# Two-layer gated cross-attention and mixture of experts on one core: gathers issued inside the routing, output biases loaded in the dense pass, and the order of the attention rows changed

## The chip, the cores and the metric

The kernel runs on one core of one Trainium2 chip. The metric is device microseconds of one execution. PE is TensorE (PEld its weight loads), DVE is VectorE, ACT is ScalarE, POOL is GpSimd, SP is SyncE, which issues most DMAs.

## The reference

2 x 1024 tokens of 256 numbers go through four residual steps: cross-attention to 77 context tokens (16 heads of 16), mixture of experts (15 routed experts, top 3, and a shared expert of 1,024 hidden units), cross-attention again (without output projection), mixture of experts (8 experts, top 2).

```python
x = x + tanh(g_xattn[0]) * L0_xattn(layernorm(x), ctx, ctx, mask, Wq, bq, Wk, bk, Wv, bv, Wo, bo)
x = x + tanh(g_ffn[0])   * L0_ffn(layernorm(x), sW1, sb1, sW2, sb2, rW1, rb1, rW2, rb2, gW, gb)
x = x + tanh(g_xattn[1]) * L1_xattn(layernorm(x), ctx, mask, q_w, q_b, k_w, k_b, v_w, v_b)
x = x + tanh(g_ffn[1])   * L1_ffn(layernorm(x), Wg, bg, W1, b1, W2, b2)
# L0_ffn(x): shared_expert(x) + sum over top 3 of softmax(x gW + gb)_e * expert_e(x) + x
# L1_ffn(x): sum over top 2 of renormalised softmax((x Wg + bg) / 5)_e * expert_e(x)
# expert(x): gelu(x W1 + b1) W2 + b2
```

## The kernel before

Tokens are taken in 16 tiles (NT) of 128 rows (P). The residual stream lives on chip in `x_all`. Each layer runs four blocks, one after another, and at the end of a block all engines wait for each other: attention (`attention`), routing (`route`), experts (`experts`), weighted sum of the expert rows (`combine`). Inside a block each engine runs its own list, written out by hand and ordered by semaphores.

**Attention** is a software pipeline over steps n from -3. In step n PE computes the scores of tile n+1 (L534), turns the probabilities of tile n in three rounds (L548), makes queries of tile n+2 (L565), turns the normalised input `xn` of tile n+3 (L579) and the normalised output rows `rows_n` of tile n-OUT (L584), in the first layer projects tile n-1 (L589), adds routing logits (L600) and sums values over keys (L607). OUT is 3 in the first layer and 2 in the second. L579 and L584 write one bank and signal together.
- POOL in a step: the pow that makes 1/sigma of the updated tile n-UPD (L505; UPD is 2 in the first layer, 1 in the second), which waits for DVE's variance (L672); then `xn` of tile n+3 (L510), in the first layer an output bias added to x (L514); there also `based` (L520, L522).
- DVE in a step: residual, sums and normalisation of heads, `maxima` of the scores (L699), `keep_mean` (L671, L672; ahead of the maxima in the first layer, behind them in the second), `shift` (L703), `rows_out` (L688), `columns_low` (L694, waits for ACT's L643), `weight_low` (L710, waits for ACT's L647).
- ACT: exp (L618), copies of the turned probabilities (L623 to L627), queries, xn, xt (L635 to L643) and the high half of one piece of expert weights (`weight_high` in effect, L647).
- SP: one piece of expert weights (512 KB) a step into a ring of two (L490), once `weight_low` of two pieces before is done, and `rows_n` to the DRAM tensor `rows_normalised` (L494).

Expert weights are kept as two f16 numbers (high and low part, scaled by 16), so every product is three.

**Routing** sorts the (token, expert) pairs into slots of 128 rows with counting matmuls and comparisons on DVE. Its last instruction that matters for the experts is `row_of_slot` (L974). In the first layer PE meanwhile runs a dense pass (`Dense`) over the shared expert: 32 steps of a hidden product (L1365), Gelu (L1403), split in high and low (L1410 ACT, L1433 POOL), output product (L1378), with the remaining 18 weight pieces through a ring of `STAGES` = 4 (L1351, L1417 ACT, L1449 DVE). DVE ends it with `keep` (L1440). In the second layer there is no such pass.

**Experts** runs over 62 slot tiles in the first layer and 39 in the second: a gather of 128 rows from DRAM by POOL (L1037) four tiles ahead, transpose (L1059), hidden product (L1068), bias (L1153), Gelu (L1117), transpose (L1077), output product (L1086), bias (L1170), scatter by POOL (L1042). POOL issues the first four gathers when the block begins. In the first layer SP loads a row of hidden biases per tile (L1024) and, after the first, the output biases of all experts (L1026, 1,920 KB) into `xt_all`, which the dense pass reads until its last hidden product.

Of the kernel before, what the change touches and what calls it, by code (L numbers as in the profile page):

```python
# [31 lines left out]
P = 128  # L32
D = 256
# [58 lines left out]
GROUPS = NT // GROUP  # L92

# [13 lines left out]
class Build:  # L107
# [323 lines left out]
    def attention(self, L):  # L431
# [7 lines left out]
        with ExitStack() as tmp:  # L439
# [210 lines left out]
            def _(dve):  # L650
# [62 lines left out]
                for n in steps:  # L713
                    if out_proj:
# [49 lines left out]

    def route(self, L):
# [8 lines left out]
        logits, gate = self.logits[:, :, 0:E], self.gate[:, :, 0:K]  # L774
        with ExitStack() as tmp:
# [34 lines left out]
            number_i = sb("number_i", [P, R], I32)  # L810
            ps_route = psb("ps_route", [P, 512])
            ps_tot, ps_rank, ps_found = ps_route[:, 0:E], ps_route[:, E:E + NT * E], ps_route[:, E + NT * E:E + NT * E + 2 * R]
            q = {n: sem("q_" + n) for n in ("shifted", "exp", "mask", "counted", "iota", "step", "tile_hit", "place_hit", "token_part", "pairs", "hit")}
            dense = Dense(self, tmp, sem, q["pairs"]) if shared else None
# [3 lines left out]
            with nc.Block() as block:  # L818
# [6 lines left out]
                def _(pool):  # L825
# [62 lines left out]
                def _(dve):  # L888
# [85 lines left out]
                    step(v.tensor_tensor(self.row_of_slot[:, 0:R], tok_f[:], found[:, 0, :], ALU.add))  # L974
# [4 lines left out]
    def experts(self, L):  # L979
# [7 lines left out]
        XB = 4  # L987
# [545 lines left out]
```

## Time and profile before

| | us |
|---|---|
| median of 3 runs | 925.74 |
| lowest, highest | 922.28, 929.65 |
| the profiled execution's own time | 922.94 |
| its span, first to last instruction | 921.2 |
| mean granted TensorE clock | 0.917 of full |
| busy: PE, DVE, ACT, POOL | 767.8, 579.7, 408.1, 356.1 |

Times in the rows are microseconds from the start of the span; "[2.08 <-POOL l_xn L510]" says that the engine was idle 2.08 us before the instruction and what released it. The clock is the share of full speed that TensorE was granted; 1.00 is 2.4 GHz and 0.50 is 1.2 GHz. In the view by stretches each busy time is followed by its count of instructions.

### The profile page before, as it was taken

What the parts mean: (1) busy time and instruction counts of PE and PEld (TensorE: products, weight loads), DVE (VectorE), ACT (ScalarE), POOL (GpSimd) and SP (SyncE); (2) the same over time, 40 slices, a digit from 0 to 9 for tenths busy, and PEclk for the clock granted to TensorE, in tenths of its full rate; (3) what the DMA queues carried; (4) which work ended last, traced back from release to release, by engine and by line L of the source; (5) the groups of instructions that cost most, each with busy time, mean ns of one, the idle gap of its engine ahead of it and who ended that gap; (6) DMA issues with size and microseconds to landing.
All of it is one profiled execution on the core that took longest, in us unless ns stands there. A gap on an engine that the chain in (4) does not pass through costs nothing. (4 is left out here: it accounts for less than half of the span.)

```text
span 921.2 us, 17197 instructions
## 1 busy us (share of the span) xinstructions
PE 767.8 (83%) x5328; PEld 589.8 (64%) x5328; DVE 579.7 (63%) x1207; ACT 408.1 (44%) x832; POOL 356.1 (39%) x403
## 2 busy tenths in 40 slices
PE   4599998699994999999996795878887429999956
PEld 3487777566662777777774684667766316777735
DVE  2677778699733666666663453666666666666633
ACT  2165665376661444444443232545444114444414
POOL 2524553445442555655562003121111044555520
PEclk9999999899997999999998777997888659999988
DMA  5112222242315554555552721112112301222218
GB/s 154 49 47 86 86 69 77 62 151 92 116 47 177 154 161 162 161 161 160 157 163 90 219 68 46 52 59 85 59 58 85 156 29 59 82 81 81 82 40 274
DMA packets 53344, 96.59 MB, mean 105 GB/s; under 512 B 9382, under 2 KB 32298, under 8 KB 53132
## 3 DMA queue, kind: packets, MB, share of 16 engines
q1 hardware_dynamic: 43564, 69.00, 24.1%
q0 software_dynamic: 9696, 26.49, 8.5%
q8 instruction: 50, 0.82, 0.4%
q14 instruction: 34, 0.28, 0.1%
HBM read 75.88 MB, written 19.58 MB: 104 GB/s over the span
## 5 line engine op out<-in xcount | busy, mean ns | idle before, releaser
L1042 POOL DMA_INDIRECT expert_rows_out<-l_e_y,dest_of_slot x101 | 99.7, 987 | 125.9 <-DVE l_e_y L1170 125.9
L1086 PE MATMUL l_e_ps_y<-weights,l_e_hh 128*128 x808 | 137.9, 273 | 0.4 <-DVE l_e_hl L1161 0.4
L1068 PE MATMUL l_e_ps_h<-weights,l_e_xh 128*128 x404 | 122.7, 386 | 2.2 <-DVE l_e_h_pre L1153 2.0
L1123 ACT CAST l_e_hh<-l_e_ps_t 128x512 f16<-128x512 f32 x101 | 59.2, 586 | 137.6 <-PE l_e_ps_t L1077 137.6
L1037 POOL DMA_INDIRECT l_e_xin<-rows_normalised,row_of_slot x101 | 98.2, 973 | 47.2 <-issue 35.3
L1086 PE MATMUL l_e_ps_y<-weights,l_e_hl 128*128 x404 | 110.1, 273 | 0.0
L505 POOL TENSOR_TENSOR rstd<-rstd,neg_half 128x1 f32<-128x1 f32 x32 | 18.5, 578 | 196.6 <-DVE rstd L672 196.6
L607 PE MATMUL l_ps_ta<-l_vals,weights 128*128 128x102 f32 (+1 forms) x640 | 93.8, 312 | 0.0
L1161 DVE TENSOR_TENSOR l_e_hl<-l_e_ps_t,l_e_hh 128x512 f16<-128x512 f32 x101 | 69.9, 692 | 32.7 <-ACT l_e_hh L1123 32.7
L607 PEld LDWEIGHTS l_ps_ta<-l_vals,weights 128*128 128x128 f32 (+1 forms) x640 | 89.8, 226 | 0.2
L1086 PEld LDWEIGHTS l_e_ps_y<-weights,l_e_hh 128*128 128x128 f16 x808 | 79.1, 98 | 9.0 <-issue 0.9
L1068 PE MATMUL l_e_ps_h<-weights,l_e_xl 128*128 x202 | 77.7, 385 | 0.0
L1111 ACT CAST l_e_xh<-l_e_ps_x 128x256 f16<-128x256 f32 x101 | 37.6, 372 | 71.1 <-PE l_e_ps_x L1059 71.1
L1117 ACT ACTIVATE l_e_h<-l_e_h_pre 128x512 f32<-128x512 f32 x101 | 63.9, 633 | 5.1 <-DVE l_e_h_pre L1153 5.1
L1077 PEld LDWEIGHTS l_e_ps_t<-ident,l_e_h 128*128 128x128 f32 x404 | 50.4, 141 | 19.8 <-ACT l_e_h L1117 0.9
L1153 DVE SCALAR_TENSOR_TENSOR l_e_h_pre<-l_e_ps_h,l_e_b 128x512 f32<-128x512 f32 x62 | 42.9, 692 | 31.3 <-PE l_e_ps_h L1068 31.3
L1433 POOL TENSOR_TENSOR d_hl<-d_h,d_hh 128x512 f16<-128x512 f32 x32 | 44.0, 1376 | 47.9 <-ACT d_hh L1410 47.9
L699 DVE TENSOR_REDUCE l_smax<-l_ps_s 128x16 f32<-128x1232 f32 x32 | 45.9, 1435 | 25.4 <-PE l_ps_s L534 25.0
L1258 PE MATMUL l_c_ps_mix<-weights,l_c_diag 128*128 128x256 f32 x160 | 42.6, 435 | 22.4 <-DMA weights<-expert_rows_out 22.4
L1143 DVE TENSOR_TENSOR l_e_xl<-l_e_ps_x,l_e_xh 128x256 f16<-128x256 f32 x101 | 42.9, 425 | 28.8 <-ACT l_e_xh L1111 22.1
L1077 PE MATMUL l_e_ps_t<-ident,l_e_h 128*128 128x128 f32 x404 | 60.6, 273 | 0.4 <-DVE l_e_hl L1161 0.4
L1068 PEld LDWEIGHTS l_e_ps_h<-weights,l_e_xh 128*128 128x128 f16 x404 | 39.8, 98 | 30.4 <-issue 5.6
(204 smaller groups left out, 1540.3 us busy)
## 6 DMA issues: line engine op xcount, KB each, us to landing
weights<-in_weights SPq DMA_DIRECT2D x32, 512.0 KB, 4.1
l_e_b<-in_biases SPq DMA_DIRECT2D x62, 256.0 KB, 3.4
d_stage<-in_weights SPq DMA_DIRECT2D x18, 512.0 KB, 4.4
weights<-expert_rows_out SPq DMA_DIRECT2D x16, 384.0 KB, 5.4
rows_normalised<-l_rows_n SPq DMA_DIRECT2D x32, 128.0 KB, 1.7
weights<-expert_rows_out SPq DMA_DIRECT2D x16, 256.0 KB, 3.9
weights<-in_biases SPq DMA_DIRECT2D x1, 3072.0 KB, 11.0
x_all<-in_x SPq DMA_DIRECT2D x4, 512.0 KB, 7.1
```

The lines of the kernel that those rows point to most:

```text
L607: mm = nc.tensor.matmul(ps_av[:, w0:w0 + VW, :].rearrange("p h e -> p (h e)"), probs_t[0:chunk_rows(c), c, :], vals[0:chunk_rows(c), n // ...
L699: nc.vector.tensor_reduce(smax[:, a % 2], scores, AX_X, ALU.max).then_inc(smax_done, 1)
L1037: nc.gpsimd.indirect_dma_start(xin[:, a % XB, :], None, self.xd, bass.IndirectOffsetOnAxis(ap=self.row_of_slot[:, a:a + 1], axis=0)).then_ ...
L1042: nc.gpsimd.indirect_dma_start(self.yg, bass.IndirectOffsetOnAxis(ap=self.dest_of_slot[:, c:c + 1], axis=0), y[:, c % 2, :], None).then_in ...
L1068: mm = nc.tensor.matmul(ps_h[:], part[:, t % 2, c, :], weight(t, w, c * HID, HID), start=(c == 0 and part is xh and w == 0), stop=(c == DC ...
L1077: mm = nc.tensor.transpose(ps_t[:, c * P:(c + 1) * P], h[:, t % 2, c * P:(c + 1) * P], self.ident[:])
L1086: mm = nc.tensor.matmul(ps_y[:, t % 2, 0:D], part[:, t % 2, c, :], weight(t, w, DC * HID + c * D, D), start=(c == 0 and part is hh and w = ...
L1117: nc.scalar.activation(h[:, t % 2, :], h_pre[:], ACT.Gelu).then_inc(h_ready, 1)
L1123: nc.scalar.copy(hh[:, t % 2].rearrange("p c t -> p (c t)"), ps_t[:]).then_inc(hh_ready, 1)
L1143: nc.vector.tensor_tensor(xl[:, t % 2].rearrange("p c t -> p (c t)"), ps_x[:, t % 2, 0:D], xh[:, t % 2].rearrange("p c t -> p (c t)"), ALU ...
L1161: nc.vector.tensor_tensor(hl[:, t % 2].rearrange("p c t -> p (c t)"), ps_t[:], hh[:, t % 2].rearrange("p c t -> p (c t)"), ALU.subtract).t ...
L1433: self.nc.gpsimd.tensor_tensor(self.hl[:, i % self.HB, :], self.h[:, i % 2, :], self.hh[:, i % self.HB, :], ALU.subtract).then_inc(self.hl ...
```

## The change

- Attention, POOL: `xn` of tile n+3 and the bias come first in a step and the pow last; in the second layer POOL also makes `rows_n` (before: DVE), between the two.
- Attention, DVE: in the first layer `rows_out` moves ahead of `maxima`; `weight_low` handles the piece of step n-1 in place of n and stands ahead of `columns_low`.
- Routing: the input buffers `xin` of the experts are allocated by `route`, and POOL issues the first four gathers in it: in the first layer one behind each of its last four `d_hl`, in the second behind its comparisons. The first waits for `row_of_slot` (`rows_known`). To make room, `STAGES` is 3.
- The output biases are loaded by SP in the dense pass, once its last hidden product is done.
- In the second layer's routing ACT ends with a Gelu of one number.

```diff
-                    if inside(n - UPD):
-                        c = n - UPD
-                        pool.wait_ge(mean_done, c + 1)
-                        nc.gpsimd.tensor_tensor(self.rstd[:, c:c + 1], self.rstd[:, c:c + 1], self.half[:, 0:1], ALU.pow).then_inc(rstd_done, 1)
                     if inside(n + 3):
...
+                    if not out_proj and inside(n - OUT):
+                        c = n - OUT
+                        pool.wait_ge(rstd_done, c + 1)
+                        if c >= 2:
+                            pool.wait_ge(self.rows_stored[c % 2], 16 * (c // 2))
+                            pool.wait_ge(tx_turned, n + 2)
+                        nc.gpsimd.tensor_scalar(rows_n[:, c % 2, :], self.x[:, c, :], self.mean[:, c:c + 1], self.rstd[:, c:c + 1],
+                                                ALU.subtract, ALU.mult).then_inc(rows_ready, 1)
+                    if inside(n - UPD):
+                        c = n - UPD
+                        pool.wait_ge(mean_done, c + 1)
+                        nc.gpsimd.tensor_tensor(self.rstd[:, c:c + 1], self.rstd[:, c:c + 1], self.half[:, 0:1], ALU.pow).then_inc(rstd_done, 1)
...
                             keep_mean(n - 2)
+                        if inside(n - OUT):
+                            rows_out(n - OUT)
...
                         shift(n + 1)
+                    if inside(n - 1):
+                        weight_low(n - 1)
                     if inside(n - OUT):
-                        rows_out(n - OUT)
                         columns_low(n - OUT)
-                    if inside(n):
-                        weight_low(n)
...
+    def gather(self, a):
+
+        self.nc.gpsimd.indirect_dma_start(self.xin[:, a % XB, :], None, self.xd,
+                                          bass.IndirectOffsetOnAxis(ap=self.row_of_slot[:, a:a + 1], axis=0)).then_inc(self.x_in[a % XB], 16)
+
+    def first_gather(self, pool, a):
+
+        if a == 0:
+            pool.wait_ge(self.rows_known, 1)
+            for u in range(2):
+                pool.wait_ge(self.rows_stored[u], 8 * NT)
+        self.gather(a)
...
+                    for a in range(XB):
+                        self.first_gather(pool, a)
...
+                    nc.scalar.activation(unused[:], self.ident[0:1, 0:1], ACT.Gelu)
...
-                    step(v.tensor_tensor(self.row_of_slot[:, 0:R], tok_f[:], found[:, 0, :], ALU.add))
+                    v.tensor_tensor(self.row_of_slot[:, 0:R], tok_f[:], found[:, 0, :], ALU.add).then_inc(self.rows_known, 1)
...
-                        if t == 0:
-                            sp.dma_start(b2, ins["biases0"][shared:n_exp, HID:BCOLS].unsqueeze(0).broadcast_to([P, E, D])).then_inc(tables_in, 16)
...
-    STAGES = 4
+    STAGES = 3
...
+        sp.wait_ge(self.h_done, self.n)
+        sp.dma_start(b.out_bias_table(MAXE - self.shared),
+                     ins["biases0"][self.shared:MAXE, HID:BCOLS].unsqueeze(0).broadcast_to([P, MAXE - self.shared, D])).then_inc(b.tables_in, 16)
...
             self.nc.gpsimd.tensor_tensor(self.hl[:, i % self.HB, :], self.h[:, i % 2, :], self.hh[:, i % self.HB, :], ALU.subtract).then_inc(self.hl_ready, 1)
+            if i >= self.n - XB:
+                self.b.first_gather(pool, i - self.n + XB)
```

## Rows read from the trace of the kernel before

**Rows 1.** By stretches: length, busy us PE, PEld, DVE, ACT, POOL, clock, DMA share, GB/s.

```profile
63.67:163.01 99.34, 90.04 (x724) 76.14 (x723) 76.68 (x144) 59.02 (x130) 46.17 (x56) 1.00 0.24 76
...
276.70:287.30 10.60, 0.02 (x1) 0.03 (x1) 1.64 (x4) 0.00 (x0) 4.09 (x4) 0.66 0.51 178
287.30:500.00 212.70, 207.94 (x1488) 152.05 (x1488) 138.48 (x248) 92.30 (x186) 117.44 (x120) 0.98 0.51 154
577.00:712.30 135.30, 107.08 (x751) 91.63 (x750) 90.70 (x166) 64.97 (x136) 23.04 (x26) 0.87 0.21 65
```

**Rows 2.** Waits in 577 to 712.3: who for whom, us, times, longest.

```profile
PE l_ps_tx L579 <- POOL l_xn L510: 22.5, 12, 2.3
```

**Rows 3.** Order of time, second attention: start, us, what, idle before and releaser.

```profile
663.07 0.41 PE L579 MATMUL l_ps_tx<-ident,l_xn 128*128 128x128 f32 x2 [1.41 <-POOL l_xn L510]
...
669.80 1.43 DVE L703 TENSOR_TENSOR weights<-l_ps_s,l_smax 128x1232 f32<-128x1232 f32 x1
...
669.97 0.56 POOL L505 TENSOR_TENSOR rstd<-rstd,neg_half 128x1 f32<-128x1 f32 x1 [7.05 <-DVE rstd L672]
...
670.52 1.28 POOL L510 TENSOR_SCALAR l_xn<-x_all,mean,rstd 128x256 f32<-128x256 f32 x1
...
671.95 0.41 PE L579 MATMUL l_ps_tx<-ident,l_xn 128*128 128x128 f32 x2 [2.08 <-POOL l_xn L510]
```

**Rows 4.** View by stretches, one microsecond behind such a gap.

```profile
632.00:633.00 1.00, 1.00 (x11) 0.94 (x10) 0.00 (x0) 0.68 (x3) 0.00 (x0) 0.50 0.75 169
```

**Rows 5.** Groups by line, DVE, 577 to 712.3: count, busy, mean ns, idle before.

```profile
L710 DVE SCALAR_TENSOR_TENSOR weights<-weights 128x1024 f16<-128x1024 f32 x14 | 17.2, 1226 | 10.8 <-ACT weights L647 10.8
```

**Rows 6.** Order of time in the dense pass, POOL and DVE.

```profile
227.25 1.45 POOL L1433 TENSOR_TENSOR d_hl<-d_h,d_hh 128x512 f16<-128x512 f32 x1 [0.61 <-ACT d_hh L1410]
...
228.16 1.62 DVE L1449 SCALAR_TENSOR_TENSOR weights<-d_stage,weights 128x1024 f16<-128x1024 f32 x1 [0.47 <-ACT weights L1417]
```

**Rows 7.** Waits in 63.67 to 163.01, first attention.

```profile
PE l_ps_tx L584 <- DVE l_rows_n L688: 9.3, 12, 2.0
```

**Rows 8.** DMA issues, page part 6: count, KB each, us to landing.

```profile
weights<-in_weights SPq DMA_DIRECT2D x32, 512.0 KB, 4.1
...
d_stage<-in_weights SPq DMA_DIRECT2D x18, 512.0 KB, 4.4
```

**Rows 9.** Order of time, dense pass: row numbers, a low, a high, last hidden product.

```profile
249.92 0.22 DVE L974 TENSOR_TENSOR row_of_slot<-l_tok_f,l_found 128x62 int32<-128x62 f32 x1
...
256.81 1.32 DVE L1449 SCALAR_TENSOR_TENSOR weights<-d_stage,weights 128x1024 f16<-128x1024 f32 x1 [1.28 <-ACT weights L1417]
...
264.81 1.05 ACT L1417 ACTIVATE weights<-d_stage 128x1024 f16<-128x1024 f32 x1
...
269.88 1.46 PE L1365 MATMUL d_ps_h<-xt_all,weights 128*128 128x512 f16 x6
```

**Rows 10.** Order of time, from dense pass to experts, first layer.

```profile
276.69 1.66 DVE L1440 SCALAR_TENSOR_TENSOR x_all<-d_ps_y,tanh_gates_scaled,x_all 128x256 f32<-128x256 f32 x4 [9.47 <-PE d_ps_y L1383]
...
279.47 1.25 POOL L1037 DMA_INDIRECT l_e_xin<-rows_normalised,row_of_slot  x1 [5.53 <-issue]
...
279.99 0.43 SPq L1026 DMA_DIRECT2D xt_all<-in_biases  x1
...
287.28 0.69 PE L1059 MATMUL l_e_ps_x<-ident,l_e_xin 128*128 128x128 f32 x2 [10.63 <-DMA l_e_xin<-rows_normalised,row_of_slot]
```

**Rows 11.** Order of time, from routing to experts, second layer.

```profile
750.84 0.19 DVE L974 TENSOR_TENSOR row_of_slot<-l_tok_f,l_found 128x39 int32<-128x39 f32 x1
...
752.28 1.11 POOL L1037 DMA_INDIRECT l_e_xin<-rows_normalised,row_of_slot  x1 [7.79 <-SPq L988]
...
755.21 0.69 PE L1059 MATMUL l_e_ps_x<-ident,l_e_xin 128*128 128x128 f32 x2 [6.54 <-DMA l_e_xin<-rows_normalised,row_of_slot]
...
756.21 0.95 POOL L1037 DMA_INDIRECT l_e_xin<-rows_normalised,row_of_slot  x1 [0.30 <-issue]
...
760.60 0.63 ACT L1117 ACTIVATE l_e_h<-l_e_h_pre 128x512 f32<-128x512 f32 x1 [1.74 <-DVE l_e_h_pre L1153]
```

More of the change, by code:

```diff
@@ L92 @@
 GROUPS = NT // GROUP
+XB = 4
 class Chain:
@@ L711, in weight_low @@
                                                    op0=ALU.mult, op1=ALU.subtract).then_inc(w_low, 1)
-                for n in steps:
+                for n in range(-3, NT + LOG):
                     if out_proj:
@@ L762, in expert_of_tiles, with out_bias_table @@
         step(v.tensor_copy(self.eid[:, 0:R], eid_f[:]))
+    def out_bias_table(self, E):
+        return self.xt[:].rearrange("p w c t -> p (w c t)")[:, 0:2 * E * D].bitcast(F32).rearrange("p (e n) -> p e n", e=E)
+    def gather(self, a):
[7 more added lines that the diff above has]
+        self.gather(a)
     def route(self, L):
@@ L774, in route @@
         logits, gate = self.logits[:, :, 0:E], self.gate[:, :, 0:K]
+        self.gather_ctx = ExitStack()
+        self.xin = self.gather_ctx.enter_context(nc.sbuf_tensor(pre + "xin", [P, XB, D], F32))
         with ExitStack() as tmp:
@@ L810, in route @@
             number_i = sb("number_i", [P, R], I32)
+            unused = sb("unused", [1, 1], F32)
             ps_route = psb("ps_route", [P, 512])
@@ L813, in route @@
             q = {n: sem("q_" + n) for n in ("shifted", "exp", "mask", "counted", "iota", "step", "tile_hit", "place_hit", "token_part", "pairs", "hit")}
+            self.rows_known, self.tables_in, self.x_in = sem("rows_known"), sem("tables_in"), [sem(f"x_in{u}") for u in range(XB)]
             dense = Dense(self, tmp, sem, q["pairs"]) if shared else None
@@ L986, in experts @@
         sem = lambda name: self.sem(pre + name)
-        XB = 4
         with ExitStack() as tmp:
@@ L990, in experts @@
             psb = lambda name, shape: tmp.enter_context(nc.psum_tensor(pre + name, shape, F32))
-            xin = sb("xin", [P, XB, D], F32)
+            xin = self.xin
             xh, xl = sb("xh", [P, 2, DC, P], F16), sb("xl", [P, 2, DC, P], F16)
@@ L999, in experts @@
                 b1 = sb("b1", [P, BB, HID], F32)
-                b2 = self.xt[:].rearrange("p w c t -> p (w c t)")[:, 0:2 * E * D].bitcast(F32).rearrange("p (e n) -> p e n", e=E)
+                b2 = self.out_bias_table(E)
             ps_x, ps_h, ps_t, ps_y = psb("ps_x", [P, 2, 512]), psb("ps_h", [P, HID]), psb("ps_t", [P, HID]), psb("ps_y", [P, 2, 512])
@@ L1004, in experts @@
             h_turned, hh_ready, hl_ready = sem("h_turned"), sem("hh_ready"), sem("hl_ready")
-            y_done, y_ready, tables_in = sem("y_done"), sem("y_ready"), sem("tables_in")
-            x_in = [sem(f"x_in{u}") for u in range(XB)]
+            y_done, y_ready = sem("y_done"), sem("y_ready")
+            x_in = self.x_in
             y_stored = [sem(f"y_stored{u}") for u in range(2)]
@@ L1024, in _ @@
                         sp.dma_start(b1[:, t % BB, :], ins["biases0"][bass.ds(e, 1), 0:HID].broadcast_to([P, HID])).then_inc(b1_in[t % BB], 16)
-                        if t == 0:
-                            sp.dma_start(b2, ins["biases0"][shared:n_exp, HID:BCOLS].unsqueeze(0).broadcast_to([P, E, D])).then_inc(tables_in, 16)
             @block.gpsimd
             def _(pool):
-                for u in range(2):
-                    pool.wait_ge(self.rows_stored[u], 8 * NT)
-                for n in range(-XB, N + 1):
+                for n in range(N + 1):
                     if n + XB < N:
                         a = n + XB
-                        if a >= XB:
-                            pool.wait_ge(x_turned, a - XB + 1)
-                        nc.gpsimd.indirect_dma_start(xin[:, a % XB, :], None, self.xd,
-                                                     bass.IndirectOffsetOnAxis(ap=self.row_of_slot[:, a:a + 1], axis=0)).then_inc(x_in[a % XB], 16)
+                        pool.wait_ge(x_turned, a - XB + 1)
+                        self.gather(a)
                     if n >= 1:
@@ L1168, in keep @@
                     if streamed and t == 0:
-                        dve.wait_ge(tables_in, 16)
+                        dve.wait_ge(self.tables_in, 16)
                     nc.vector.scalar_tensor_tensor(out=y[:, t % 2, :], in0=ps_y[:, t % 2, 0:D], scalar=1.0 / WSCALE, in1=out_bias_row(e_of[t]),
@@ L1185, in _ @@
                         columns_low(t + 4)
+        self.gather_ctx.close()
     def combine(self, L):
```

## The prediction, before the changed kernel was seen

> **What bounds the kernel now.** I read first the busy time and clock of each stage [rows 1]. TensorE (PE) is the busiest engine everywhere, but not equally. In the loop of experts of the first layer it is busy 207.94 of 212.70 us, so whatever lets that loop start earlier moves the end by as much, and nothing inside it is touched. In the attention of the first layer PE is busy 90.04 of 99.34 us over 12 tiles (8.28 us a tile), in that of the second 107.08 of 135.30 us over 14 tiles (9.66 us a tile). The second does less work in a tile (no output projection) and takes longer, at a mean clock of 0.87 against 1.00. That is the largest anomaly of the profile. Between dense pass and experts PE stands for 10.60 us.
>
> Second, the waits and the order of time in the second attention [rows 2, 3]. PE idles before its transpose of xn (L579) 22.5 us in 12 tiles, 1.88 us each, until POOL has made xn. The rows in order of time say why: POOL sat 7.05 us waiting for the variance of this tile before its pow (L505, 669.97), and only behind it came xn of a tile three ahead (L510, 670.52), whose inputs had long been there. PE's L579 starts 1.43 us after that start. So xn is queued behind a pow it does not need. The reader is to see two L579, at 663.07 and 671.95: 8.88 us apart, of which 2.08 idle; this tile ran at full clock, so PE's own work is 6.8 us a tile. Third, behind such a gap the clock is 0.50, that is 1.2 of 2.4 GHz, though PE is busy all of that microsecond [rows 4]; in the first attention, with shorter gaps, it stayed at 1.00 [rows 1].
>
> **The change, part by part.** *Second attention.* POOL now does xn first, then rows_n (taken from DVE), then the pow. rows_n of tile n-2 needs the pow of the step before, so neither waits for this step's DVE. Behind the pow stands then only the next step's xn, which PE wants a tile later: the pow starts 2.0 us before this step's L579 and takes 0.56, xn 1.28 [rows 3], so xn has some 7 us of room. The 1.88 us goes. What is late next? PE alone would need 6.8. DVE is busy 90.70/14 = 6.48 us a tile [rows 1]; it loses rows_n (0.40) and, since weight_low moves to a step in which its high part exists and columns_low behind it, also the waits for ScalarE (10.8 us over the loop before weight_low alone [rows 5]). That leaves 6.1 us. But POOL now works 1.28 + 1.28 + 0.56 = 3.1 us a tile (rows_n on POOL is the same form as xn, so the same 1.28), and its two long ones fall beside weight_low, which did not overlap any POOL work before (14 times, mean 1.226 us [rows 5]). In the dense pass, the same kind of DVE instruction took 1.62 us where it began at 228.16 with a POOL instruction running until 228.70: it ended 1.08 us after that one's end [rows 6]. So it is held until POOL is done. DVE's max and shift are not: the shift took 1.43 us with pow and xn on top of it [rows 3]. I therefore charge weight_low with one block of 0 to 1.28 us, and take 0.8: DVE 6.9, and 7.0 for the period, as DVE and PE wait for each other once a tile. 14 x (9.66 - 7.0) = 37.2 us. Bounds: no block, PE alone, 6.8: 40.0 us; two whole blocks, 6.1 + 2.56 less what still hides behind PE, 8.4: 17.6 us. With 7.0 PE idles 0.2 us in a tile, less than in the first attention, so I expect clock 1.00.
>
> The Trainium skill ("SBUF — State Buffer", section on the two separate sides) says that VectorE and GpSimd share a port pair as an exclusive lock, held for the whole instruction, and that a VectorE operation with two SBUF inputs takes part against a GpSimd operation that reads SBUF. By that rule the trace agrees, with weight_low held to 1.62 us and shift at 1.43; it speaks against moving rows_n to POOL, and were every POOL instruction of a step to hit a two-input one, the step would be 6.1 + 3.1 = 9.2 and the gain here 6 us.
>
> *First attention.* DVE's rows_n goes ahead of the maxima, the pow behind xn and bias, weight_low one step later. PE idles before L584 for rows_n 9.3 us in 12 tiles, 0.78 each [rows 7]. With it gone PE needs 8.28 - 0.78 = 7.5; DVE is busy 76.68/12 = 6.39 and may be held by POOL's xn (1.28 in the other attention), 7.7. I take 7.55: 12 x 0.73 = 8.8 us, bounds 9.4 and (held twice, period 8.0) 3.4. The moved rows_n delays maxima and shift by 0.4 us, which PE does not wait for. weight_low a step later delays SP's load of the next piece but one: in the second attention it is issued near the end of step n-1, lands 4.1 us later [rows 8], and ScalarE converts it after L579, by my estimate 5 us into step n (L579 stands behind half of the 6.8 us of PE's work, then three copies of ScalarE). Cost 0, cover 1 us; if landing took over 6 us each load would hold ScalarE and the exp behind it.
>
> At the ends of both loops weight_low(15) sits ahead of columns_low and the second one's rows_n takes 1.28 on POOL in place of 0.40; a later DVE item is 0.3 us later in one, a wait is shorter in the other: 0.
>
> *Dense pass.* The stage ring has 3 slots for 4, so load k waits for low k-3. The tightest pair: low 14 ends 256.81 + 1.32 = 258.13, load 17 lands 4.4 us later [rows 8] at 262.5, its high starts 264.81 [rows 9]: 2.3 us of slack, 0 us, and that slack is the cover. Four gathers of 0.95 to 1.25 us plus 0.30 issue go behind POOL's last four d_hl. A step of PE there is a hidden product of 1.46 us [rows 9] and a second one of the same 12 products' size, 2.6 to 2.9; d_hl and a gather take 1.2 + 1.5, so they fit or cost 0.1 us. Row numbers were ready at 250.1 [rows 9], so no gather waits.
>
> *First hand-over* [rows 10]. Before: DVE ends at 278.35, POOL issues the first gather at 279.47, SP the output biases (1,920 KB) at 279.99, and PE starts at 287.28, 7.8 us after the first gather was issued. The gather crosses the 1.9 MB load. After: gathers 0 and 1 are issued near 266 and 269 and land within some 4 us; the big load goes out when the last hidden product is done (271.34 [rows 9]) and has 8 us before the experts begin. PE starts when the block opens, about 280.0: 7.3 us. Bounds: 5 (the first bias row, b1, lands behind the big load) and 10.3 (the clock, 0.66 on average in those 10.60 us [rows 1], stays up and spares half of the 6 us of cold work that follow). Gathers 2 and 3 may cross the load and are wanted only after 284.
>
> *Second hand-over* [rows 11]. Here nothing runs beside the gathers: they wait for the row numbers (DVE ends 751.03) and then all four are issued inside the routing block, whose end waits for POOL. They took from 752.28 to 757.16, 4.9 us; starting at 751.1 they end at 756.0, and the hand-over that took 1.25 us (751.03 to 752.28) puts PE at 757.2 in place of 755.21: a loss of 2.0 us, bounds 1 and 5 (if leaving the block also waits until the last gather has landed). The Gelu table load moves under the routing, but it was hidden: ScalarE idled another 1.74 us behind it before its first Gelu, until h_pre was there [rows 11]. 0 us. In the first layer the table line is never reached.
>
> **Sum.** -37.2 - 8.8 - 7.3 + 2.0 = -51.3 us. The profiled execution took 922.94 us (span 921.2), 2.8 under the median of 925.74: 871.6 against it, 874.4 against the median. I forecast 874.
>
> **Rivals.** (a) *The clock does not come back.* PE keeps a mean of 0.87 in the second attention and only the stall goes: 14 x 1.88 = 26.3 us for 37.2; total -40.4, 885. For it: dips follow gaps of 2 us only loosely; in one tile no dip came. Against: gaps shrink to a few tenths. (b) *DVE is the bound through POOL.* weight_low is held twice a tile, period 8.4 in the second and 8.0 in the first attention: -17.6 - 3.4, with the hand-overs' -5.3 that is -26.3, 899. For: the held instruction [rows 6]. Against: it was held once, not twice, and there are two POOL instructions a tile beside one weight_low. (c) *The early gathers gain nothing*, because they land late behind the load or PE waits for b1: -44 in place of -51.3, 882. For: the same 1.9 MB still crosses two of them. (d) *Slower.* If every POOL instruction held DVE, not only the two-input case, the first attention's step would be 6.39 + xn, pow and three more of about 0.8 each = 10.6 (28 us more), the second's 9.2 (6 less): 28 - 6 - 5.3 = +17, 943. It decides from 1.9 us of holding in a first-attention tile and 3.6 in a second. Against it stands the shift at 1.43 us under two POOL instructions [rows 3].
>
> **How the numbers follow.** Forecast (868 to 881) 0.55; (a) 0.18; (b) 0.12; (c) 0.08; (d) 0.02; 0.03 for a step that frees nothing (within 1%); 0.02 faster than 864. The range 864 to 901 takes the forecast, (a), (b) and (c), with a little for the scatter of the runs. This kernel's measurements can tell a change of about 1%; everything but (d) and the void case is faster by more: 0.95 faster, 0.03 same, 0.02 slower.
>
> **What would show it.** Right: L579 and L584 without idle; exp to exp 7.0 us at clock 1.00 in the second attention and 7.55 in the first; some weight_low of 1.5 to 2.2 us; PE's first product of the experts 3.3 us after the dense pass; in the second layer 6 us after the row numbers. Wrong: DVE idle-free at 8 us a tile (b); clock under 0.95 in the second attention (a); ScalarE waiting for d_stage or for staged weights; PE waiting for xin or h_pre at the first experts (c).

## The result, and the profile after

| us | before | after |
|---|---|---|
| median (lowest, highest), 4 runs each | 926.84 (922.28, 929.65) | 858.61 (857.46, 862.08) |
| the profiled execution: its time, its span | 922.94, 921.2 | 857.99, 856.0 |
| mean granted clock | 0.917 | 0.940 |

The ratio is 0.927, with an interval of 0.923 to 0.932: 68 us, where 51 were forecast. The kernel is faster, as predicted, and faster than the lower end of the range (864).

The view by stretches of the changed kernel, for [rows 1] (length, busy us of PE, PEld, DVE, ACT, POOL, clock, DMA share, GB/s): 12 tiles of the first attention, the first hand-over, the first experts, the weighted sum and the preparation of layer two, 14 tiles of the second attention.

```profile
65.33:153.28 87.95, 87.51 (x720) 75.88 (x720) 72.38 (x143) 57.74 (x130) 48.58 (x54) 1.00 0.28 91
269.22:272.74 3.52, 0.00 (x1) 0.01 (x1) 0.00 (x1) 0.00 (x0) 0.00 (x0) 0.67 0.12 41
272.74:482.37 209.63, 206.39 (x1488) 152.16 (x1488) 138.05 (x248) 92.30 (x186) 116.45 (x119) 0.99 0.53 153
482.37:541.21 58.84, 37.23 (x157) 30.67 (x157) 24.84 (x88) 18.04 (x56) 5.18 (x4) 0.79 0.43 131
556.21:646.64 90.43, 88.47 (x755) 75.82 (x755) 82.96 (x152) 63.65 (x136) 43.11 (x39) 1.00 0.31 95
```

The second attention is the first thing to see: 90.43 us for 135.30, PE busy 98% of it, clock 1.00 for 0.87. DVE is busy 5.93 us a tile, less than PE.

The order of time in it, for [rows 2, 3]:

```profile
605.76 1.43 DVE L712 TENSOR_TENSOR weights<-l_ps_s,l_smax 128x1232 f32<-128x1232 f32 x1
605.92 0.56 POOL L523 TENSOR_TENSOR rstd<-rstd,neg_half 128x1 f32<-128x1 f32 x1 [3.12 <-DVE rstd L681]
605.99 0.38 PE L588 MATMUL l_ps_tx<-ident,l_xn 128*128 128x128 f32 x2
...
606.20 0.38 PE L593 MATMUL l_ps_tx<-ident,l_rows_n 128*128 128x128 f32 x2
...
606.48 1.22 POOL L507 TENSOR_SCALAR l_xn<-x_all,mean,rstd 128x256 f32<-128x256 f32 x1
...
607.10 1.22 DVE L719 SCALAR_TENSOR_TENSOR weights<-weights 128x1024 f16<-128x1024 f32 x1
...
607.69 1.73 POOL L518 TENSOR_SCALAR l_rows_n<-x_all,mean,rstd 128x256 f32<-128x256 f32 x1
...
608.24 0.42 DVE L703 TENSOR_TENSOR xt_all<-l_ps_tx,xt_all 128x256 f16<-128x256 f32 x1
```

In this tile both transposes (L588 of xn, L593 of rows_n; L579 and L584 before) start without idle. POOL makes the next xn right behind the pow, a whole tile ahead of its use. xn (606.48 to 607.70) lies half over weight_low (607.10), which takes 1.22 us all the same.

The first hand-over, for [rows 10]: last keep of DVE, the gathers, the load of the output biases, first product of the experts.

```profile
257.00 2.01 POOL L781 DMA_INDIRECT l_xin<-rows_normalised,row_of_slot  x1 [0.19 <-issue]
...
262.05 0.38 SPq L1381 DMA_DIRECT2D xt_all<-in_biases  x1
...
264.88 0.39 PE L1409 MATMUL d_ps_y<-weights,d_hh 128*128 128x256 f16 x2 [0.24 <-POOL d_hl L1464]
264.99 0.96 POOL L781 DMA_INDIRECT l_xin<-rows_normalised,row_of_slot  x1 [0.16 <-issue]
267.56 1.66 DVE L1473 SCALAR_TENSOR_TENSOR x_all<-d_ps_y,tanh_gates_scaled,x_all 128x256 f32<-128x256 f32 x4 [9.67 <-PE d_ps_y L1414]
...
272.74 1.11 PE L1086 MATMUL l_e_ps_x<-ident,l_xin 128*128 128x128 f32 x4 [5.21 <-PEq L849]
```

And the second, for [rows 11]:

```profile
682.96 0.19 DVE L1008 TENSOR_TENSOR row_of_slot<-l_tok_f,l_found 128x39 int32<-128x39 f32 x1
683.44 1.12 POOL L781 DMA_INDIRECT l_xin<-rows_normalised,row_of_slot  x1 [6.83 <-DVE row_of_slot L1008]
...
687.37 0.95 POOL L781 DMA_INDIRECT l_xin<-rows_normalised,row_of_slot  x1 [0.30 <-issue]
...
691.34 0.90 PE L1086 MATMUL l_e_ps_x<-ident,l_xin 128*128 128x128 f32 x3 [10.55 <-PEq L849]
```

PE's releaser is no longer a transfer but PE's own sequencer at L849, the line that opens the block of the routing: PE did not wait for its input, the block it stood in had not ended.

The landings, from issue, of the first layer's last gather (issued at 264.99), of the output biases (262.05) and of the second layer's last gather (687.37):

```profile
l_xin<-rows_normalised,row_of_slot POOLq DMA_INDIRECT x1, 6.4
```

```profile
xt_all<-in_biases SPq DMA_DIRECT2D x1, 1920.0 KB, 9.5
```

```profile
l_xin<-rows_normalised,row_of_slot POOLq DMA_INDIRECT x1, 2.8
```

PE starts 1.4 and 1.2 us after the last gather of its layer has landed. In the first layer the biases land at about the same moment as the gather (271.5 and 271.4), so this run alone does not say which of the two the block waits for.

The two profiled executions, laid side by side by the same events (exp is ACT's L618 and L627; each length ends where the next begins):

| stage, us | before | after | difference | forecast |
|---|---|---|---|---|
| to the last exp of the first attention | 163.01 | 153.28 | -9.7 | -8.8 |
| to the end of the last keep (dense pass) | 115.34 | 115.94 | +0.6 | 0 |
| to PE's first product of the experts | 8.93 | 3.52 | -5.4 | -7.3 |
| experts, weighted sum, preparation, to the first exp of the second attention | 282.97 | 277.87 | -5.1 | 0 |
| from its first to its second exp | 6.76 | 5.60 | -1.2 | 0 |
| from there to its last exp, 14 tiles | 135.29 | 90.43 | -44.9 | -37.2 |
| to the row numbers (routing) | 38.73 | 36.51 | -2.2 | 0 |
| to PE's first product of the experts | 4.18 | 8.19 | +4.0 | +2.0 |
| to the end of the span | 165.99 | 164.66 | -1.3 | 0 |
| sum | | | -65.2 | -51.3 |

The first line holds more than the forecast's 12 tiles. Those alone went from 99.34 us [rows 1] to 87.95, which is -11.4; the stretch ahead of them was 1.7 us longer in this profile (65.33 for 63.67), and it took 63.39 to 65.77 us over the kernels here, with the attention of before and with that of after.

### The profile page after: what moved, and what is told of

Its sections match the earlier page's. It is cut to its first block and busy times, and to the rows that moved or that the text cites. A ratio compares the mean times of both kernels' runs of the same rounds, so it can differ in the third digit from the quotient of the medians.

```text
span 856.0 us, 17196 instructions
## 1 busy us (share of the span) xinstructions
PE 739.5 (86%) x5328; PEld 568.3 (66%) x5328; DVE 569.0 (66%) x1191; ACT 405.9 (47%) x833; POOL 388.3 (45%) x419
## 5 line engine op out<-in xcount | busy, mean ns | idle before, releaser
L781 POOL DMA_INDIRECT l_xin<-rows_normalised,row_of_slot x101 | 99.0, 981 | 48.1 <-issue 29.5
L616 PE MATMUL l_ps_ta<-l_vals,weights 128*128 128x102 f32 (+1 forms) x640 | 78.0, 277 | 0.0
L616 PEld LDWEIGHTS l_ps_ta<-l_vals,weights 128*128 128x128 f32 (+1 forms) x640 | 74.1, 192 | 0.2
L523 POOL TENSOR_TENSOR rstd<-rstd,neg_half 128x1 f32<-128x1 f32 x32 | 21.3, 666 | 112.7 <-DVE rstd L681 105.2
L1170 DVE TENSOR_TENSOR l_e_xl<-l_e_ps_x,l_e_xh 128x256 f16<-128x256 f32 x101 | 42.8, 425 | 25.6 <-ACT l_e_xh L1138 18.7
```

Of the source, the lines that this page charges most:

```text
L616: mm = nc.tensor.matmul(ps_av[:, w0:w0 + VW, :].rearrange("p h e -> p (h e)"), probs_t[0:chunk_rows(c), c, :], vals[0:chunk_rows(c), n // ...
L781: self.nc.gpsimd.indirect_dma_start(self.xin[:, a % XB, :], None, self.xd, bass.IndirectOffsetOnAxis(ap=self.row_of_slot[:, a:a + 1], axis ...
```

## The experiments

Each run is given as a ratio to the kernel before of the same chip, with the interval, or as one run beside it.

**The two halves of the change.** `att_only` is the kernel before with the whole attention of the changed one. `gathers_only` is the reverse: attention of before, and the gathers, the output biases, the three slots and the Gelu line of the change.

> The kernel before with the changed attention block alone; gathers, biases, stage ring and Gelu load as before. My theory (attention carries all of the gain, the hand-overs cancel): the second attention falls from 9.66 to 6.61 us a tile, the first from 8.28 to 7.47, total 58 to 68 us under the kernel before, that is within 3 us of the whole change. Rival (the moved gathers and biases are worth the 5 us that I predicted): 5 us slower than the whole change, some 53 to 60 under before.

> The kernel before with the attention as before, and all else changed. My theory: first hand-over 5.4 us shorter, second 4.0 us longer (PE starts 8.2 us after the row numbers are done, before 4.2), total -1 to -2 us, not to be told from no change. Rival, my prediction: -7.3 + 2.0 = -5.3 us. Second rival: the unforecast 7 us in the untouched stages come from here: -8 us.

Measured: `att_only` 859.71 us (ratio 0.931, 0.926 to 0.936); `gathers_only` 920.51 (0.998, 0.994 to 1.003). The attention is the whole gain. The other half gives at one hand-over what it takes at the other. In `att_only` the hand-overs are 8.09 and 4.16 us, in `gathers_only` 3.44 and 8.16: near the sizes of before (8.93 and 4.18) and of after (3.52 and 8.19), whatever the attention does.

**Only the pow moved.** On top of the kernel before:

```diff
-                    if inside(n - UPD):
-                        c = n - UPD
-                        pool.wait_ge(mean_done, c + 1)
-                        nc.gpsimd.tensor_tensor(... ALU.pow).then_inc(rstd_done, 1)
                     if inside(n + 3):
...
+                    if inside(n - UPD):
+                        ...
+                        nc.gpsimd.tensor_tensor(... ALU.pow).then_inc(rstd_done, 1)
```

> The kernel before with one edit: on POOL the pow stands behind xn (and the bias) in a step. rows_n stays on DVE behind the shift, weight_low stays in its step. Theory A (the stall before L579 is the cause): PE no longer waits there for xn, but the next thing is late: rows_n, which DVE makes 0.35 us before xn was ready, so PE waits at L584 nearly as long (1.3 of 1.9 us), clock still under 1.00; second attention 9.0 us a tile, total -8 us. Rival B (the pow alone was the fault): second attention 6.6 to 7.5, total -30 us or more.

Measured: 906.01 us (0.981, 0.974 to 0.988). The second attention took 116.63 us, 8.34 a tile in ten of the 14. The stretch, its waits, and one tile in order of time:

```profile
577.78:694.41 116.63, 95.53 (x753) 79.56 (x753) 90.18 (x166) 64.95 (x137) 21.76 (x25) 0.95 0.25 75
```

```profile
PE l_ps_tx L584 <- DVE l_rows_n L688: 19.8, 13, 2.8
```

```profile
631.59 0.38 PE L579 MATMUL l_ps_tx<-ident,l_xn 128*128 128x128 f32 x2
...
631.68 1.43 DVE L703 TENSOR_TENSOR weights<-l_ps_s,l_smax 128x1232 f32<-128x1232 f32 x1
...
633.03 0.40 DVE L688 TENSOR_SCALAR l_rows_n<-x_all,mean,rstd 128x256 f32<-128x256 f32 x1
...
633.49 0.44 PE L584 MATMUL l_ps_tx<-ident,l_rows_n 128*128 128x128 f32 x2 [1.52 <-DVE l_rows_n L688]
```

xn is on time, and the wait is now at the next product, for rows_n, which DVE makes behind the shift. Of the wait of 1.9 us, 1.5 came back at another name. This wait had stood hidden behind the other: before the change L584 followed L579 without a wait of its own in all but two tiles, as L579 was later than rows_n. Theory A was right on the mechanism; its 9.0 us a tile was too much, as the smaller gap let most of the clock return (0.95 in the stretch, 0.87 before). In the first attention nothing moved (8.33 us a tile).

**Two lines moved.** `order_only` is `pool_order` and one more move, again with nothing else of the change:

```diff
+                    if inside(n - OUT):
+                        rows_out(n - OUT)
                     if inside(n + 1):
                         maxima(n + 1)
...
                     if inside(n - OUT):
-                        rows_out(n - OUT)
                         columns_low(n - OUT)
```

> The kernel before with two moves and nothing else: the pow behind xn (and the bias) on POOL, and rows_n, still by DVE, ahead of the maxima, in both layers. weight_low, the four slots, the gathers and the output biases stay as before. With the pow alone moved the second attention went from about 10.0 to 8.34 us a tile, PE then waiting 1.52 us for rows_n behind the shift; so this takes that wait away too. Theory: first attention 8.33 to 7.5, second 8.34 to the same value as the run with weight_low undone (6.6 to 7.4), total 51 to 62 us under before (870 to 859). Rival (rows_n ahead of the maxima delays the exp by 0.4 us and the wait moves there): second attention 7.8 or more, total 35 to 45 under before.

Measured: 867.25 us (0.941, 0.937 to 0.945), the first attention at 7.47 us a tile and the second at 6.61, as in the changed kernel. Its stretch of 14 tiles is 91.19 us against 90.43:

```profile
565.65:656.84 91.19, 89.23 (x762) 76.58 (x762) 88.04 (x166) 63.67 (x136) 21.28 (x25) 1.00 0.33 98
```

So these two moves are 44.1 of the 44.9 us of the second attention and all of the first's. rows_n moved without the pow was not run.

**The remaining parts of the attention, taken back one by one** from the changed kernel: rows_n of the second attention by DVE again (ahead of the maxima), and weight_low again at the end of the step.

```diff
-                    if not out_proj and inside(n - OUT):
-                        ... nc.gpsimd.tensor_scalar(rows_n ...)
+                    elif inside(n - OUT):
+                        rows_out(n - OUT)
```

```diff
-                    if inside(n - 1):
-                        weight_low(n - 1)
                     if inside(n - OUT):
                         columns_low(n - OUT)
+                    if inside(n):
+                        weight_low(n)
```

> The changed kernel, with the rows_n of the second attention back on DVE, now ahead of the maxima; POOL keeps xn ahead of the pow. POOL is freed of 1.28 us a tile, DVE is busy 82.96/14 = 5.93 plus 0.40 = 6.33 us a tile of a period of 6.61. Theory (what the change gains comes from the order, not from the engine): PE still waits neither for xn nor for rows_n, period 6.6 to 6.7 at clock 1.00, total within 2 us of the changed kernel. Rival (DVE's 0.40 us lies on the way from sums to maxima, shift and exp, which PE waits for): period 7.0, second attention 5 to 6 us longer, total 864. A third case: period over 8 as when only the pow was moved (8.34, there rows_n stood behind the shift).

> The changed kernel, with weight_low undone: it handles the piece of this step again and stands behind columns_low, at the end of the step, where it waits for ScalarE's high part of the same step. Theory (weight_low's move carries a part of the gain, as before the change it idled 0.77 us a tile): DVE waits again, first for ScalarE's xt, then for the high part, and goes late into the next reciprocals; period 6.9 to 7.4 in the second attention in place of 6.61, total 4 to 11 us longer than the changed kernel. Rival (PE sets the period, and DVE has 0.68 us a tile to spare): 6.6, no difference in the total. In the first attention 7.47 stays under both, as DVE has over 1 us a tile to spare there.

Measured: 860.96 us (0.938, 0.933 to 0.944; one of its four runs took 870.46) and 859.80 (0.934, 0.930 to 0.937). The stretches of their 14 tiles, the first of `rows_on_dve`, the second of `low_late`:

```profile
555.96:646.75 90.79, 88.83 (x758) 76.17 (x758) 86.98 (x165) 63.65 (x137) 21.23 (x25) 1.00 0.30 95
```

```profile
558.91:649.70 90.79, 88.82 (x759) 76.18 (x758) 84.84 (x153) 63.57 (x137) 44.76 (x39) 1.00 0.33 101
```

Each is 0.36 us longer than the changed kernel's, all of it in the last tile. With rows_n back, DVE is busy 4 us more and POOL 22 us less, and the period stays at 6.61: PE sets it, and neither engine's load counts. The theory on weight_low fell: DVE does wait for ScalarE again (5.6 us over the loop, 0.4 a tile), but out of the 0.7 us that it has to spare.

**The clock by itself.** `fill_gap` is the kernel before with work added: 14 transposes, whose result nobody reads, in front of the transpose of xn in twelve steps of the second attention, about as long as the wait.

> The kernel before, and in steps 1 and on of the second attention PE makes 14 transposes of the identity into an unused bank before it waits for xn (about 1.5 us at full clock); the work is added, nothing is taken away. Theory: the long tiles are part stall (1.9 us) and part low clock behind the stall (1.1 us); with PE busy in the gap the clock stays at 1.00 and a tile takes 8.6 to 8.9 us in place of 9.66, total 10 to 15 us under before, though PE does more. Rival (the low clock does not come from the gap, or costs nothing because DVE sets the pace): 9.6 us a tile or more, no gain.

Measured: 907.10 us (0.985, 0.980 to 0.990), period 8.81 us. The stretch, two groups in it (the values products and the added transposes), and the values products of the kernel before:

```profile
574.53:697.86 123.33, 112.72 (x923) 96.48 (x923) 90.00 (x166) 65.07 (x137) 23.05 (x26) 0.97 0.23 71
```

```profile
L611 PE MATMUL l_ps_ta<-l_vals,weights 128*128 128x102 f32 (+1 forms) x277 | 35.2, 283 | 0.0
L580 PE MATMUL l_ps_o<-ident 128*128 128x128 f32 x168 | 20.3, 273 | 0.0
```

```profile
L607 PE MATMUL l_ps_ta<-l_vals,weights 128*128 128x102 f32 (+1 forms) x273 | 48.0, 352 | 0.0
```

PE does 20.3 us more and the loop is 12 us shorter: with the gaps filled the clock is 0.97 in place of 0.87, and a values product takes 283 ns in place of 352. So some 12 us of the loss were made by the clock. A tile of the kernel before that ran at full clock fits this: it took 8.88 us with its gap [rows 3], and a tile here takes 8.81. Of a tile of 8.81 us, 1.69 (20.3/12) is filling and 0.46 was still idle, which leaves 6.66 of PE's own.

**Is weight_low held by POOL?** `lock_two_inputs` is the changed kernel with work added on POOL, in front of xn in 13 steps of the second attention (the recorded text says 16; the added instruction stands where xn is made, and that ends with tile 15):

```diff
+                            nc.gpsimd.tensor_tensor(pad[:], wide[:], wide2[:], ALU.add).then_inc(pad_done, 1)
```

> The changed kernel with work added: in each of the 16 steps of the second attention POOL first adds two 128x512 tiles that lie in SBUF into a scratch tile that nobody reads (1.16 us alone), then makes xn. It measures one thing, how long weight_low of DVE (two SBUF inputs, 1.22 us in the changed kernel though xn of POOL, one SBUF input, runs on it) takes when the POOL instruction beside it has two SBUF inputs. Theory (two inputs on both sides are needed, as with d_hl in the dense pass, where it took 1.62): those weight_low that begin under the added instruction take 1.5 us or more and end about 1.1 us after it. Rival (DVE is not held in this loop whatever POOL does): all 14 stay at 1.22 to 1.25. The period may grow from 6.61 by what DVE is held, up to 1 us a tile.

Measured: 859.35 us in one run. Order of time in that run, and DVE's group for weight_low (L726; in the changed kernel L719, 14 times, mean 1216 ns):

```profile
602.66 1.27 POOL L513 TENSOR_TENSOR l_pad<-l_keys_bd,l_vals 128x512 f32<-128x512 f32 x1
603.31 1.70 DVE L726 SCALAR_TENSOR_TENSOR weights<-weights 128x1024 f16<-128x1024 f32 x1
603.91 2.19 POOL L514 TENSOR_SCALAR l_xn<-x_all,mean,rstd 128x256 f32<-128x256 f32 x1
```

```profile
L726 DVE SCALAR_TENSOR_TENSOR weights<-weights 128x1024 f16<-128x1024 f32 x14 | 22.4, 1600 | 0.0
```

Beside the added POOL instruction, with two SBUF tensors, weight_low takes 1.70 us, 11 times of 14, and ends 1.08 after POOL's end, the same 1.08 as in [rows 6]. In the changed kernel each of the 14 weight_low begins under a POOL instruction with one such tensor (xn or rows_n) and none is held. POOL in turn is held by DVE in both cases (rows_n 1.73 and xn 2.19 us for 1.22). Even so the period stayed at 6.61 (90.43 us over the 14 tiles): a hold of 0.5 us lies within DVE's room. The 0.8 us of the prediction were not tried.

The added instruction is also twice as wide as xn. The kernel before has one case of xn's width, at the end of the first attention, where POOL adds `based` to x:

```profile
168.04 0.73 POOL L522 TENSOR_TENSOR x_all<-x_all,l_based 128x256 f32<-128x256 f32 x1
...
168.57 1.28 DVE L710 SCALAR_TENSOR_TENSOR weights<-weights 128x1024 f16<-128x1024 f32 x1 [0.53 <-ACT weights L647]
```

It ends 1.08 us after POOL's end as well, so the width is not the reason. The number of tensors is what the held cases share; that it is the cause is not shown, as xn is also another operation, and as the pow, two tensors of one column, did not hold weight_low (1.22 us beside it, twice, behind the first attention of the changed kernel).

**What ends a block?** Three edits to the changed kernel. `gathers_early` issues the first layer's four gathers five dense steps earlier; `bias_back` puts the load of the output biases back into the experts; `l1_back` puts the second layer's first gathers back into the experts.

```diff
-            if i >= self.n - XB:
-                self.b.first_gather(pool, i - self.n + XB)
+            if self.n - XB - EARLY <= i < self.n - EARLY:
+                self.b.first_gather(pool, i - self.n + XB + EARLY)
```

```diff
-        sp.wait_ge(self.h_done, self.n)
-        sp.dma_start(b.out_bias_table(MAXE - self.shared), ...)
...
+                        if t == 0:
+                            sp.dma_start(b2, ...).then_inc(self.tables_in, 16)
```

```diff
-                    for a in range(XB):
-                        self.first_gather(pool, a)
...
+                if not streamed:
+                    for a in range(XB):
+                        self.first_gather(pool, a)
```

> The changed kernel, with the four first-layer gathers five steps of the dense pass earlier, so that they are issued and landed long before the 1,920 KB load of the output biases. In the changed kernel DVE ends the dense pass at 269.22 and PE starts the experts at 272.74, 3.52 us later; the load lands near 271.55 (issued 262.05, 9.5 us); before the change, with no transfer under way, the blocks changed in about 1.1 us. Theory A, a block ends only when every transfer that it issued has landed, SP's load too: the gathers' place does not matter, PE starts 3.4 to 3.6 us after DVE's end, total within 1 us of the changed kernel's 858.6 plus scatter. Theory B, the end waits for POOL's gathers alone, which the load slows (6.0 us to landing): PE starts 1.1 to 1.6 us after DVE's end, total 2 us less.

> The changed kernel, with the load of the output biases back in the first step of the experts, as before the change; the gathers stay in the dense pass. Theory A (a block ends only when its own transfers have landed, SP's load among them): the last gather is issued at about 265 and lands, nothing beside it, before DVE's end, so PE starts the experts 1.1 to 1.6 us after DVE's end in place of 3.52, and the load hides behind the first 12 us of the experts: 2.0 us less in all, unless the first hidden-bias row or the first output waits for the load. Theory B (only gathers count) expects the same start here; the two differ in the run with the gathers earlier. Rival C, that the start of a block after the dense pass costs 3.5 us whatever is under way (fetching its instructions): PE starts 3.5 us after DVE's end here too, total unchanged.

> The changed kernel, with the first gathers of the second layer issued when the block of the experts begins, as before the change. Theory (a block ends only when POOL's gathers, issued in it, have landed): PE starts the experts 4.1 to 4.2 us after the row numbers, as before, in place of 8.1 to 8.2; 4 us less in all. Rival (the 8.2 us come from something else in that block, the table load of Gelu on ScalarE, which stays): 8.2 remains, total unchanged.

Measured: 856.50 us (0.931, 0.928 to 0.934), 864.25 (0.941, 0.937 to 0.945), and 857.64 in one run. The first hand-over of `gathers_early`:

```profile
262.43 0.38 SPq L1382 DMA_DIRECT2D xt_all<-in_biases  x1
...
267.75 1.66 DVE L1474 SCALAR_TENSOR_TENSOR x_all<-d_ps_y,tanh_gates_scaled,x_all 128x256 f32<-128x256 f32 x4 [8.91 <-PE d_ps_y L1415]
...
270.63 0.65 PE L1087 MATMUL l_e_ps_x<-ident,l_xin 128*128 128x128 f32 x4 [2.92 <-PEq L850]
```

The transfers of this stretch (KB, us from issue to landing):

```profile
xt_all<-in_biases SPq DMA_DIRECT2D x1, 1920.0 KB, 8.7
```

PE starts 1.22 us after DVE's end (269.41), though SP's load lands at 271.1 only (262.43 + 8.7). The block had ended with it under way, as it did in `best` below (PE at 269.08, load landed at 260.88 + 8.5 = 269.4). So theory A fell, and B holds: the block waits for POOL's gathers, not for SP's load. That the total of this run lies 2.1 us under the changed kernel's is no more than the scatter of the runs. `l1_back` shows the other side: row numbers to PE 3.96 us in place of 8.19. The hand-over of `bias_back` is 1.22 us too (nothing slows its gathers there), but it pays later: its second row of hidden biases stands behind the 1,920 KB.

```profile
DVE l_e_h_pre L1182 <- DMA l_e_b<-in_biases: 4.9, 1, 4.9
```

Its first output comes 17.42 us after PE's first product, in the changed kernel 11.22. So the load's new place is right; it was the gathers beside it that were late.

**Both hand-overs mended.** `best` joins `gathers_early` and `l1_back`.

> The changed kernel with both hand-overs mended: the four first-layer gathers five steps of the dense pass earlier, and the second-layer ones back in the block of the experts. From the single runs: 2.3 us less at the first hand-over (1.22 in place of 3.52) and 4.0 less at the second. Theory: 6.3 us less than the changed kernel, 850 to 854, ratio to before about 0.92. Rival (the gathers among DVE's weight_low and d_hl steps hold the dense pass up by more than the hand-over saves): first keep later by over 1 us against start of the dense pass, total 855 to 858.

Measured: 854.04 us (850.66 to 858.17, six runs), ratio 0.926 (0.923 to 0.929). Its hand-overs are 1.22 and 3.99 us, together 6.5 less than in the changed kernel, as expected. The dense pass keeps its length (115.75 us for 115.94), so the rival is out. The median is 4.6 us below the changed kernel's, but the two were not timed side by side and the intervals of the ratios overlap: the gain is shown in the trace, and not settled as a time. Its profiled execution gives back 5.2 us in stages that no edit touches, as the stretch of weighted sum and preparation shows (after: 58.84 us at clock 0.79):

```profile
477.52:542.59 65.07, 42.70 (x156) 34.40 (x157) 24.85 (x88) 18.04 (x56) 5.19 (x5) 0.71 0.38 118
```

## Why the prediction was right or wrong

- **What bounds the second attention: right, with one wait overlooked.** xn queued behind a pow that it does not need, and a clock that falls behind the gap. It missed that a second wait, for rows_n behind the shift, stood in the shadow of the first. The change removes both, so the sum did not suffer; for the pow alone the same reasoning would have given far too much: it is worth 18.7 of the 37.2 us forecast.
- **Period of 7.0 us: this step failed, and is the largest miss among the edits** (-44.9 for -37.2, 0.54 us a tile). Three things were in it. First, "PE's own work" of 6.8 us was 6.61, below the bound that I called "PE alone": 6.8 was read from a tile with a gap in it, and `pool_order`, with a gap of 1.52, gives 8.34 - 1.52 = 6.82 again, `fill_gap`, with 0.46, 6.66. PE loses some 0.2 us around a gap beyond the idle time shown. It is not the clock, which was 1.00 in these tiles, and it is there in the first attention too, also at 1.00: PE's busy time over the 12 tiles fell from 90.04 to 87.51 us, 0.21 each. What it is was not tried. Second, the 0.8 us of holding charged to weight_low, which made DVE the bound at 6.9, did not come: 1.22 us beside xn. `lock_two_inputs` shows that even a real hold of 0.5 us would not have moved the period. Third, the sum set a steady period against a mean: the changed loop's mean is 6.46, as its first and last tiles are shorter than 6.61.
- **The same miss by idle and busy time.** PE's idle time in the stretch fell from 28.2 to 2.0 us (135.30 - 107.08, 90.43 - 88.47), by 26.3 us, which is what 14 x 1.88 gives. Its busy time for the same work fell by 18.6 us, where the forecast left 37.2 - 26.3 = 10.9. So the stall was sized right, and what a gap adds to the work around it was not.
- **The rule of the lock.** In `lock_two_inputs` weight_low was held until POOL's two-input instruction was done. The Trainium skill ("SBUF — State Buffer", section on the two separate sides) says that a two-input VectorE operation and a GpSimd operation that reads SBUF exclude each other and that the one that starts first keeps the ports; this trace agrees with that rule, and so does rows_n, held behind weight_low. xn does not: it began 0.62 us ahead of weight_low, ran on for 0.60 us beside it and did not hold it. The measurement decides: with one SBUF tensor POOL did not hold DVE here. I had carried over the hold seen with d_hl, an instruction of two tensors, to one of one.
- **The clock comes back: right** (1.00), rival (a) out. `fill_gap` sizes it at some 12 us of the 45.
- **First attention: right mechanism, gain too small in the sum.** The 12 tiles gave -11.4 us for -8.8, beyond the bound of 9.4. The 9.3 us of waits for rows_n went, as forecast; the other 2.5 us are the 0.21 us a tile above, a term that the sum did not have. (The steady period went from 8.33 to 7.47 us; the mean, which the sum used, from 8.28 to 7.33, where 7.55 was forecast.) The pow's move alone did nothing there.
- **Weight_low's move and rows_n on POOL: costed with care and worth 0.36 us each.** The DVE load that I summed was not what set the period.
- **First hand-over: the term was mis-sized**, -5.4 for -7.3. "PE starts when the block opens" was right; that it opens at about 280.0, 1.65 us after DVE's end at 278.35, was not: it took 3.52, as the block waits until the last gather has landed, and that one crosses the 1.9 MB. A part of rival (c)'s mechanism happened, in another form: a gather was late, and it was the end of the block that waited, not PE for its input. With the gathers earlier it took 1.22 us.
- **Second hand-over: mis-sized**, +4.0 for +2.0. The bound of 5 had the right condition, the wait until the last gather has landed, and I took the value without it. One fact priced both hand-overs, and I had doubted it in one only.
- **Ring of three slots, gathers between d_hl, Gelu, loop tails at 0: right**, within 0.6 us over the dense pass. PE waits 0.24 us for the last d_hl, and the Gelu table is on no path: `l1_back`, with the same Gelu line, has the short hand-over.
- **Untouched stages at 0: failed in this profile**, -9.8 us together, more than any one miss. 2.2 of them, in the routing, may follow from the warm end of the attention: `fill_gap`, which changes nothing there, also has 36.4 us in place of 38.7. The 5.1 between the first experts and the second attention do not belong to the change: over the kernels here that stage took 277.6 to 284.0 us, 283.1 in `best` and 277.9 in the changed kernel, at a clock of 0.71 and 0.79 in the weighted sum, from instructions that are the same.
- **The range.** The result, 858.61, lies 15 us under the forecast of 874. Between the two profiled executions 13.9 us separate -65.2 from -51.3: 7.7 from the second attention, 9.8 from the untouched stages, and the other lines together take 3.6 back. Its low end allowed 10 us below the forecast. The terms' own bounds added up to -58.7, and it left the stages outside the edits no scatter, though a clock of 0.73 from the end of the first experts to the second attention (500 to 577 us) said that they had some to give. The 68 us between the medians hold some scatter too: the kernel before took 926.84 by its four runs here and 920.71 to 923.19 by 7 to 13 runs beside the experiments, and `low_late` and `rows_on_dve`, whose stretches differ from the changed kernel's by 0.36 us, gained 61 and 60 us beside it.

## What to carry to other kernels

A view of waits names only the last of the things that an instruction and its neighbours wait for; before pricing the removal of a wait, look at when the next product's input was ready too. Here one move gave 19 us and both together 44. In these runs a block whose gathers were issued by GpSimd did not end until they had landed: issue them well before its end and away from a large load (1.22 us for 3.52), or in the next block (3.96 for 8.19). A gap on TensorE costs more than its own length: of the 44.9 us here 26.3 were idle time and 18.6 slower work around it, some 12 of them by the clock.

## What the runs showed of the hardware that was not expected

- The end of a block waited for the indirect gathers of GpSimd (3.5 and 8.2 us from the last work to the next block's first product) and not for a direct load issued by SyncE (1.22 us with the load still under way). PE started 1.4 and 1.2 us after the last gather had landed.
- A two-tensor VectorE instruction was held by a two-tensor GpSimd instruction (1.70 us for 1.22) but not by one with a single SBUF tensor (1.22 us, 14 times). The held instruction ended 1.08 us after GpSimd's recorded end, with a GpSimd instruction of 128x512 and with one of 128x256.
- At a clock of 1.00 TensorE lost some 0.2 us around each gap beyond the idle time shown (90.04 us busy for 87.51 over 12 tiles).
- Adding 20.3 us of products to a loop with gaps made it 12 us shorter (123.33 for 135.29).
